# One wide square pass and one sum pass for the head norms, in place of four squares with sums

### Which function is being tuned?

```python
def rms_norm(x, weight, eps=EPS):
    var = jnp.mean(jnp.square(x.astype(jnp.float32)), axis=-1, keepdims=True)
    xn = x.astype(jnp.float32) * jax.lax.rsqrt(var + eps)
    return weight * xn
...
q = rms_norm((x @ Wq).reshape(Bx, Sx, H, D), gq)
k = rms_norm((x @ Wk).reshape(Bx, Sx, KV, D), gk)
v = (x @ Wv).reshape(Bx, Sx, KV, D)
```

### What does the change do?

ScalarE squares a whole bank of 128x512 in one pass into SBUF (f32), for R into one of two buffers. A new step on VectorE sums each block of 128 columns to the four mean squares. The bank of an R is free once ScalarE has squared it. In the first batch the items R from the second on stand one slot earlier, where there is one. VectorE sums a K in its own slot and norms it in the next, as before.

```diff
-        k_sq = sbs("k_sq", [P, KV, HD], BF16)
+        k_sq = sbs("k_sq", [P, KV, HD], F32)
+        q_sq = sbs("q_sq", [P, 2, 4, HD], F32)
...
-        slots[n - 1].append(("R", n))
+        slots[max(n - 2, 0)].append(("R", n))
...
-    read_by = {..., "R": q_squares_ready, ...}
+    read_by = {..., "R": q_squared, ...}
...
         def k_squares(t):
             wait_full(act, ("K", t))
             if t:
                 act.wait_ge(k_squares_ready, t)
-            if t >= 2:
-                act.wait_ge(rk_ready, t - 1)
-            for h in range(KV):
-                ins = act.activation(k_sq[:, h, :], ring_of(("K", t))[:, h * HD:(h + 1) * HD], ACT.Square,
-                                     scale=HD ** -0.5 / WS, accum_out=k_ms[:, t % 2, h:h + 1])
-            ins.then_inc(k_squares_ready, 1)
+            act.activation(k_sq[:, :, :], ring_of(("K", t))[:, :].rearrange("p (h d) -> p h d", h=KV), ACT.Square,
+                           scale=HD ** -0.5 / WS).then_inc(k_squared, 1)
         def q_squares(n):
             b, j = divmod(n, PAIRS)
             wait_full(act, ("R", n))
-            if n >= 2 * PAIRS:
-                act.wait_ge(rq_ready, n - 2 * PAIRS + 1)
-            for qt in range(QT):
-                for i in range(2):
-                    o = (qt * 2 + i) * P
-                    blk = ring_of(("R", n))[:, o:o + P]
-                    ins = act.activation(blk, blk, ACT.Square, scale=HD ** -0.5,
-                                         accum_out=q_ms[:, b % 2, qt, 2 * j + i:2 * j + i + 1])
-            ins.then_inc(q_squares_ready, 1)
+            if n >= 2:
+                act.wait_ge(q_squares_ready, n - 1)
+            act.activation(q_sq[:, n % 2, :, :], ring_of(("R", n))[:, :].rearrange("p (a d) -> p a d", a=4), ACT.Square,
+                           scale=HD ** -0.5).then_inc(q_squared, 1)
...
+        def k_sums(t):
+            dve.wait_ge(k_squared, t + 1)
+            if t >= 2:
+                dve.wait_ge(rk_ready, t - 1)
+            dve.tensor_reduce(k_ms[:, t % 2, :], k_sq[:, :, :], AX.X, ALU.add).then_inc(k_squares_ready, 1)
+        def q_sums(n):
+            b, j = divmod(n, PAIRS)
+            dve.wait_ge(q_squared, n + 1)
+            if n >= 2 * PAIRS:
+                dve.wait_ge(rq_ready, n - 2 * PAIRS + 1)
+            dve.tensor_reduce(q_ms[:, b % 2, :, 2 * j:2 * j + 2], q_sq[:, n % 2, :, :].rearrange("p (q i) d -> p q i d", q=QT),
+                              AX.X, ALU.add).then_inc(q_squares_ready, 1)
...
             for it in slots.get(s - 1, []):
                 if it[0] == "K":
-                    item(it)
+                    k_normed(it[1])
...
             for it in slots[s]:
-                if it[0] != "K":
+                if it[0] == "K":
+                    k_sums(it[1])
+                else:
                     item(it)
```

More of the change, by code:

```diff
@@ L245, in build @@
     q_squares_ready = sem("q_squares_ready")
+    q_squared = sem("q_squared")
+    k_squared = sem("k_squared")
     rq_ready = sem("rq_ready")
@@ L388, in wait_full @@
         eng.wait_ge(ring_filled, turn[it] + 1)
-    read_by = {"xT": xnT_ready, "K": kn_ready, "V": v_ready, "Q": q_ready, "R": q_squares_ready, "kT": kT_ready, "Y": x1_ready, "cT": ctxT_ready, "kv": kv_ready,
+    read_by = {"xT": xnT_ready, "K": kn_ready, "V": v_ready, "Q": q_ready, "R": q_squared, "kT": kT_ready, "Y": x1_ready, "cT": ctxT_ready, "kv": kv_ready,
                "kS": k_rows_ready, "W": w_turned_ready, "xT2": x2T_ready, "q": xq_ready, "qs0": q_rows_ready, "qs1": q_rows_ready}
@@ L1251, in item @@
             if it[0] == "K":
+                k_sums(it[1])
                 k_normed(it[1])
+            if it[0] == "R":
+                q_sums(it[1])
             if it[0] == "V":
```

### What did one profiled run look like?

The page is one execution under the profiler, slowest core; times in us unless marked ns, Lnnn a source line. Parts: engine busy times, 40 slices in busy tenths (PEclk is TensorE's granted clock), DMA queues, the critical chain, the costliest instruction groups (busy, mean ns, idle before and its releaser), DMA issues.

```text
span 607.5 us, 14324 instructions
## 1 busy us (share of the span) xinstructions
PE 490.4 (81%) x5046; PEld 366.7 (60%) x5046; DVE 470.2 (77%) x888; ACT 452.0 (74%) x1164; POOL 195.7 (32%) x359
## 2 busy tenths in 40 slices
PE   3788998989889989876877877787776777886887
PEld 1566885889679957665555555555545555555445
DVE  5678858685768576877688999989898989987654
ACT  5598977587859756766179898888888888888432
POOL 2345545155415444453111221212221212121333
PEclk9999999999999989999689899979998989878799
DMA  8640000000000300000000000000000000000001
GB/s 276 192 140 2 2 2 1 2 3 1 2 1 2 122 2 2 2 2 0 1 1 3 2 1 1 2 2 2 1 2 1 1 3 2 2 1 2 1 19 52
DMA packets 10246, 12.97 MB, mean 21 GB/s; under 512 B 748, under 2 KB 8000, under 8 KB 10176
## 3 DMA queue, kind: packets, MB, share of 16 engines
q1 hardware_dynamic: 10176, 12.06, 6.1%
HBM read 11.01 MB, written 1.05 MB: 20 GB/s over the span
## 4 chain that ended last, share of the span: by engine, by line
PE 34%; issue 31%; DVE 14%; ACT 10%; POOL 9%; DMA 1%; POOLq 0%; DVEq 0%; SPq 0%; ACTq 0%
PE bank L1443 7%; PE bank L1513 6%; POOL xbias L633 4%; PE bank L1556 4%; ACT levels L874 3%; PE big L1761 2%; PE big L1528 2%; PE big L1543 2%; PE big L1669 2%; DVE xmax L1217 2%; PE bank L1620 2%; DVE pT_lo L1028 2%; PE bank L1500 1%; PE bank L1777 1%; PE bank L1717 1%
## 5 line engine op out<-in xcount | busy, mean ns | idle before, releaser
L874 ACT ACTIVATE levels<-big,xbias,xq_scale 128x1024 uint16<-128x1024 f32 x128 | 154.1, 1204 | 40.3 <-POOL xbias L633 38.8
L1217 DVE TENSOR_REDUCE xmax<-big 128x1 f32<-128x1024 f32 x128 | 156.2, 1222 | 25.2 <-PE big L1669 24.0
L1669 PE MATMUL big<-q_parts,q_rows 96*128 96x512 bf16 x256 | 84.2, 414 | 57.1 <-ACT levels L874 51.4
L633 POOL TENSOR_SCALAR xbias<-xmax,xq_scale 128x1 f32<-128x1 f32 x128 | 37.0, 289 | 207.0 <-DVE xmax L1217 201.8
L1717 PE MATMUL bank<-identB,levels 128*128 128x128 bf16 x1024 | 84.8, 230 | 0.7 <-ACT levels L874 0.7
L562 POOL TENSOR_TENSOR probs<-probs,rsum 128x256 f32<-128x256 f32 (+1 forms) x64 | 53.0, 828 | 96.4 <-DVE rsum L1019 96.3
L1729 PEld LDWEIGHTS bank<-xnT_hi,levelsT 128*128 128x128 bf16 x1024 | 46.0, 99 | 34.2 <-issue 7.1
L759 ACT ACTIVATE probs<-big,ebias,rq 128x128 f32<-128x128 f32 (+1 forms) x128 | 64.7, 519 | 2.3 <-DVE ebias L1011 2.1
L1669 PEld LDWEIGHTS big<-q_parts,q_rows 96*128 96x128 bf16 x256 | 16.8, 102 | 80.5 <-ACT levels L874 73.2
L1717 PEld LDWEIGHTS bank<-identB,levels 128*128 128x128 bf16 x1024 | 64.0, 103 | 1.5 <-ACT levels L874 0.8
L1320 DVE CAST levelsT<-bank 128x1024 bf16<-128x1024 uint16 x80 | 54.5, 681 | 2.2 <-PE bank L1717 2.2
(11 more groups left out here) (195 smaller groups left out, 1280.6 us busy)
## 6 DMA issues: line engine op xcount, KB each, us to landing
stage<-in_L_attn_Wq SPq DMA_DIRECT2D x4, 512.0 KB, 7.8
q_parts<-in_L_attn_Wo SPq DMA_DIRECT2D x1, 2048.0 KB, 15.7
stage<-in_L_ffn_w SPq DMA_DIRECT2D x2, 640.0 KB
ctx_sb<-in_ctx SPq DMA_DIRECT2D x1, 1024.0 KB, 6.1
out<-x_sb SPq DMA_DIRECT2D x8, 128.0 KB, 1.7
x_sb<-in_x SPq DMA_DIRECT2D x1, 768.0 KB, 10.6
stage<-in_L_ffn_w SPq DMA_DIRECT2D x1, 682.0 KB, 6.8
stage<-in_L_attn_Wk SPq DMA_DIRECT2D x1, 512.0 KB, 4.0
```

What stands on the lines that cost most here:

```text
L633: pool.tensor_scalar(xbias[:, n % 4, :], xmax[:, n % 4, :], xq_scale[:, t % 2, h:h + 1], LN255, ALU.mult, ALU.add).then_inc(xbias_ready, 1)
L874: act.activation(levels[:, n % 3, :], ps_x[n % 2][:, :, :].rearrange("p a b -> p (a b)"), ACT.Exp, bias=xbias[:, n % 4, :], scale=xq_scale ...
L1217: dve.tensor_reduce(xmax[:, n % 4, :], ps_x[n % 2][:, :, :].rearrange("p a b -> p (a b)"), AX.X, ALU.max, negate=True).then_inc(xmax_ready, 1)
L1669: ins = pe.matmul(ps_x[n % 2][:, c, :], q_rows[:, t % 2, h, :], k_rows[:, h // 2, c * 512:(c + 1) * 512], start=True, stop=True)
```

### What were the times without the change?

| | before |
|---|---|
| median of 3 runs | 606.22 us |
| lowest, highest | 604.71, 612.0 us |
| span of the profiled execution | 607.5 us |
| PE busy | 490.4 us (81%) |
| DVE busy | 470.2 us (77%) |
| ACT busy | 452.0 us (74%) |
| POOL busy | 195.7 us (32%) |
| squares of R (L716): activations, then reads of the sum | 35.8 us, 27.2 us |

### What happened to the run time?

New time over old: 1.0113, so slower.

The changed kernel is slower. Its median is 615.32 us over 16 runs (611.34 to 669.4) against 608.17 us over 16 runs of the kernel before; the ratio is 1.0113 with a 95% interval of 1.009 to 1.0136, about 7 us. The span of the profiled execution is 613.9 us, 6.4 us more than before.

The account below looks back on a forecast made before the run. It took TensorE as busiest from 75 us on, ScalarE only from 35 to 75 us. Gains of 2 us there and some 1 us later, less well under 1 us for later sums, took 606.2 to 603.5 us, range 597 to 609.

Parts of the forecast that it names:

- the one on latency: Self-attention, each item's sums: ready 0.16 us later than before (0.61 + 0.68 - 1.13), costing well under 1 us.
- The step on gains: Self-attention: TensorE's idle time may shrink by 2 us from 35 to 75 us and some 1 us later.
- the first stretch: Self-attention from 35 to 75 us, where ScalarE was taken as busiest: 36.5 us against TensorE's 33.7 and VectorE's 32.6.
- The way to the other side: 35 to 75 us: VectorE, at 38.7 of 40 us, waits for squares and holds up TensorE; 612 us, no own chance.
- nine sums of the first stretch: 35 to 75 us: some 9 items' sums moved to VectorE, 6.1 us in all; at full cost, 0.68 us each.
- The earlier place of the query items: 35 to 75 us: query norms a slot earlier, named as part of why TensorE's idle time may shrink by 2 us.
- The base: Whole kernel before the change: 606.2 us, from which the forecast took off 2 to 3 us.

### Why was the prediction wrong?

The kernel was to come out 2 to 3 us faster, at 603.5 us; it came out about 7 us slower, 615.3 against 608.2 us.

- **The main cause: the sum of a key tile became a link of the chain that frees a PSUM bank, and stands there behind other work in the queues of VectorE and GpSimd.** The chain is ScalarE's squares, the sum, GpSimd's root, VectorE's norm, and only then TensorE's next projection into that bank. It took 3.3 us for each of the first two key tiles before and takes 4.2 and 5.4 us now; for the third and fourth it went from 3.9 and 4.6 to 5.5 and 6.2 us. TensorE's wait for these norms in the first 75 us rose from 3.6 to 7.6 us, the 0.6 us before the turning of the second key tile included. With the key half of the change alone the kernel took 613.56 us, a ratio of 1.0091 to the kernel before; with the query half alone 608.94 us, a ratio of 0.9998. With all the changed work kept, but the second key sum put ahead of the first norm on VectorE and the root of a key tile ahead of that of a query item on GpSimd, it took 609.58 us, a ratio of 1.0031 in place of 1.0113.
- **The step that failed** was the one on latency: "An item's sums come 0.16 us later than before", "which costs well under 1 us". It added the lengths of the two operations (0.61 + 0.68 less 1.13 us) and left out where the second stands in its engine's queue. The lengths were right to a hundredth, 0.60 and 0.68 us. But the sum of the first key tile starts 0.76 us after its squares end, behind the splitting of the weights, and that of the second 2.00 us after, behind a norm that itself waits for GpSimd. And it treated 40 items alike, where only 8, the key tiles, have TensorE waiting behind their norm; of these the first four cost most, where the pipeline is still being filled.
- **The step on gains** hoped for 2 us in the first stretch, since ScalarE was busiest there with 36.5 of 40 us, and for 1 us later from a shorter hold on the banks. The 21 us came off ScalarE (452.0 to 430.8 us busy) and bought nothing that was seen: with the query half alone ScalarE was busy for 434.3 us, so it brings 18 of them, and the time did not move (the interval allows a gain of up to 2.1 us). A high busy share at the start of the kernel was not what TensorE waited for; it waited 3.6 us for the norms of the key tiles already before.
- **The way to the other side** that was given put the loss on VectorE, "waiting in order for ScalarE's squares", which holds up what TensorE needs, at 612 us. This happened, but not where it was feared: at the fifth key tile, near 106 us, VectorE waits 0.50 us for the squares and then sums, the weights that it splits next come 1.2 us late, and TensorE's wait for them goes from 0.47 to 1.66 us. All four kernels that sum the keys on VectorE lose these 1.2 us there, the three others do not. The price was wrong: it laid the cost on nine sums of the first stretch at 0.68 us each, and the query sums, most of the nine, cost nothing by their amount. That 612 us came near is luck.
- **The earlier place of the query items** was taken for a small gain. Alone it does nothing (607.92 us, ratio 1.0002). Together with VectorE's query sums and the keys as before it costs: 612.41 us, ratio 1.0069. GpSimd takes the root of a query item ahead of that of the key tile in the same slot, the query sum comes late from VectorE, and GpSimd began with the fourth key tile 3.7 us after its sums were ready (51.04 against 47.30 us), where it had been 1.3 us.
- **The clock** was not in the sum. The granted clock of TensorE was 0.57 from 25 to 29 us and 0.62 from 55 to 59 us, behind waits for key tiles, where it had been 1.00 at the same work; 12 matmuls took 2.74 us there against 1.48. It is the other part of the first 3.1 us lost: 1.8 by the chain, 1.3 by the clock. The Trainium skill ("Trainium Architecture — The Big Picture", "What this means for kernel authors") says that TensorE runs at 1.2 or 2.4 GHz by its recent activity, and the trace agrees. The waits alone do not settle when it falls: with the key half alone they were as long (3.06, 0.58 and 2.29 us, against 2.43, 0.58 and 2.29) and the clock kept 1.00. How much of the median is clock stays open; in that kernel it kept 1.00 up to 75 us in the profiled execution, and the median was still 613.56 us. Nor can the measured losses of the parts be added to that of the whole: 5.5 us (3.7 to 7.3) for the keys alone and 4.2 us (2.1 to 6.3) for the query side with its earlier place come to more than the 7 us measured.
- **The base** was 606.2 us from three executions, and 608.17 over sixteen. That is 2 of the 12 us between forecast and result; the other 10 are the change itself, forecast at 2 to 3 us off and measured at 7 us more.

### What carries over to other kernels?

Before moving a step from one engine to another, find what is released at the end of the chain it belongs to, and read from the timeline what stands ahead of the step in the new engine's queue; that wait, not the length of the operation, is the price. Here 0.16 us more was expected by lengths and 2.1 us more was measured for one tile, while 32 equal sums with nobody waiting right behind them showed no cost. Look also at what stands behind the step in the new queue: an engine that waits for the step's input holds up all of it. If a step has to be moved, put it into time in which the new engine is already waiting, and give work that frees a shared bank the first place on every engine it passes.

### What did the runs show of the hardware that was not expected?

GpSimd's root of 128x4 takes 1.01 us, but 2.05 us when it starts just after VectorE has started a split with two operands in SBUF. GpSimd and then VectorE in the changed kernel, around 36 us:

```profile
35.95 2.05 POOL L533 TENSOR_TENSOR rq<-q_ms,minus_half 128x4 f32<-128x4 f32 x1
```

```profile
35.92 1.22 DVE L1234 SCALAR_TENSOR_TENSOR wo_lo<-q_parts,wo_hi 128x1024 f16<-128x1024 f32 x1
```

The root ends 0.86 us after the split does (38.00 against 37.14), as if nearly all of it had been done only then. In the same kernel a root that started at 39.64, beside the next split (39.43 to 40.65), took 1.88 us and ended 0.87 us after it. The Trainium skill ("GPSIMD Engine Reference", "Key points") names this contention with VectorE instructions that have two SBUF inputs, and the trace agrees. Beside a longer split (107.84 to 109.66 us) the root of the fifth key tile took 2.59 us and ended 0.87 us after it. It matters here because the later of the two, a query item's, stands ahead of the root of the third key tile, whose sums were ready at 39.52 us and which GpSimd took up only at 41.61.

Four squares of 128x128 with their sums, two records each, cost ScalarE far less than the records add up to: 1.13 us from the first start to the next work, where the means of the records (0.29 and 0.21 us) add up to 2.0. This one was foreseen, and it held: the wide pass saved 0.5 us an item (21.2 us over 40), not 1.4.
